# The last unit's scales shared by two engines, three signs and four schedules moved, in a gated cross-attention block

### What is the reference?

```python
x = x + tanh(g_xattn) * attention(layernorm(x), ctx, ctx)
h = layernorm(x)
# ffn: w_gate, w_up (2048, 512), w_down (512, 2048)
def h_bitlinear(x, w):
    xq = act_quant(fwht(x))      # round(x * 127/max|x|) / scale, per token
    wq = weight_quant(w)         # round(w / mean|w|) in -1, 0, 1, times mean|w|
    return xq @ wq.T
gate, up = h_bitlinear(h, w_gate), h_bitlinear(h, w_up)
x = x + tanh(g_ffn) * h_bitlinear(silu(gate) * up, w_down)
```

### What was edited?

In the last unit DVE scales pieces 0, 2, 4, 6 of Z and ACT pieces 1, 3, 5, 7; GpSimd's pieces are gone. Three outputs of the kept unit, where there were two, stand between these pieces. 11 of the kept unit's first 16 products stand ahead of the last transform instead of 8, and the transpose that opens the last chain stands after 11 products more instead of 24. The signs 21, 22 and 23 move from the end of the first unit to the gate and up of the second. In the two loop turns two roundings move ahead of the last two gates, and the second output behind the statistics of the next unit. Steps of the input quantisation move in all transforms that carry it. ACT's loop over two units is written out.

```diff
-        FIRST_TURN, FIRST_HAD, SECOND_TURN = (0, 3, 7, 10), (2, 6, 9, 12), (6, 10, 13, 16)
-        INPUT_PEAK, INPUT_ROUND = {3: 0, 7: 1, 10: 2, 13: 3}, {4: 0, 8: 1, 11: 2, 13: 3}
-        PEAKS = {5: 0, 6: 1, 9: 2, 12: 3}
+        FIRST_TURN, FIRST_HAD, SECOND_TURN = (0, 3, 6, 9), (2, 5, 8, 11), (6, 9, 12, 15)
+        INPUT_PEAK, INPUT_ROUND = {3: 0, 6: 1, 9: 2, 12: 3}, {4: 0, 7: 1, 10: 2, 13: 3}
+        PEAKS = {5: 0, 8: 1, 11: 2, 14: 3}
-        LAST_DVE, LAST_ACT, LAST_POOL = (0, 2), (1, 3, 6), (4, 5, 7)
-        KEPT_OUT = {1: 2, 4: 3}
+        LAST_DVE, LAST_ACT = (0, 2, 4, 6), (1, 3, 5, 7)
+        AHEAD = 11
+        KEPT_OUT = {1: 1, 3: 2, 5: 3}
+        SIGN_LAST = {3: 21, 5: 22, 7: 23}
...
-            pool.wait_ge(sem("c_sc"), NU)
-            for p in LAST_POOL:
-                z = Z[:, 8 * p:8 * p + 8, :]
-                sc = z_sc[:, 8 * p:8 * p + 8].unsqueeze(2).broadcast_to([P, 8, P])
-                pool.tensor_tensor(z, z, sc, ALU.mult).then_inc(sem("last_pool"), 1)
...
-            project_kept(0, 0, NC // 2)
+            project_kept(0, 0, AHEAD)
             transform(last_u, None)
-            project_kept(0, NC // 2, NC)
-            project_kept(1)
+            project_kept(0, AHEAD, NC)
+            project_kept(1, 0, 6)
             pe.wait_ge(sem("mz_done"), last_u.times(8, 9))
             pe.wait_ge(sem("y_low"), last_u.times(16, 16))
             pe.transpose(ps[0:NG, 4, 0:P], mz[:, :], ident_f[:, :]).then_inc(sem("c_t1"), 1)
-            project_kept(2, 0, NC // 2)
+            project_kept(1, 6, NC - 1)
             chain_back(last_u)
-            project_kept(2, NC // 2, NC)
+            project_kept(1, NC - 1, NC)
+            project_kept(2)
...
-                if ob >= 10:
+                if 10 <= ob < 15:
                     sign(2 * NGU + ob - 10)
-            for h in range(2 * NGU + 6, 2 * NCH):
-                sign(h)
-            with act.Fori(0, NU - 2) as i:
-                evacuate(Index(i, 0), Index(i, 1))
+            for u in range(NU - 2):
+                evacuate(Index(None, u), Index(None, u + 1))
                 for ob in range(NC):
-                    silu(Index(i, 1), ob)
-                apply(Index(i, 2), 0)
-                act.wait_ge(sem("d_done"), Index(i, 0).times(UB, UB))
+                    silu(Index(None, u + 1), ob)
+                    if u == 0 and ob in SIGN_LAST:
+                        sign(SIGN_LAST[ob])
+                apply(Index(None, u + 2), 0)
+                act.wait_ge(sem("d_done"), UB * (u + 1))
...
-            def gates_and_chain(u, prev):
+            def gates_and_chain(u, prev, more=False):
...
+                        if more and ob >= 14:
+                            rounding(prev, ob - 10)
...
-                gates_and_chain(Index(i, 1), Index(i, 0))
-                for p in range(4, 8):
-                    rounding(Index(i, 0), p)
+                gates_and_chain(Index(i, 1), Index(i, 0), more=True)
+                rounding(Index(i, 0), 6)
+                rounding(Index(i, 0), 7)
                 dve.wait_ge(sem("c_f"), Index(i, 0).times(1, 1))
                 output(Index(i, 0), 0)
                 front_statistics(Index(i, 2), 0)
                 front_statistics(Index(i, 2), 1)
-                output(Index(i, 0), 1)
                 front_statistics(Index(i, 2), 2)
                 front_statistics(Index(i, 2), 3)
+                output(Index(i, 0), 1)
...
             output(kept_u, 0, f_tok, KEPT_TO)
-            output(kept_u, 1, f_tok, KEPT_TO)
             chain_end(u, f_tok_last)
...
                 if p in LAST_ACT:
                     dve.wait_ge(sem("last_act"), LAST_ACT.index(p) + 1)
-                elif p in LAST_POOL:
-                    dve.wait_ge(sem("last_pool"), LAST_POOL.index(p) + 1)
```

### What does the profiler show before the change?

The page is one execution under the profiler, slowest core; times in us unless marked ns, Lnnn a source line. Parts: engine busy times, 40 slices in busy tenths (PEclk is TensorE's granted clock), DMA queues, the critical chain, the costliest instruction groups (busy, mean ns, idle before and its releaser), DMA issues.

```text
span 494.4 us, 9153 instructions
## 1 busy us (share of the span) xinstructions
PE 466.4 (94%) x3130; PEld 299.0 (60%) x3130; DVE 400.4 (81%) x769; ACT 278.4 (56%) x445; POOL 221.6 (45%) x316
## 2 busy tenths in 40 slices
PE   7999999999999999889899899899989999999957
PEld 7656566566566344378644578744558854488624
DVE  4889987897977669859899939998957988989771
ACT  4488886676867778886433147533216643367310
POOL 4254566898976444842009354005734202910310
PEclk9999999999999999999999999999999999999979
DMA  6999120011131040000102710100550100540077
GB/s 190 325 348 336 40 52 12 24 42 25 33 97 23 21 172 1 0 6 17 23 1 44 143 69 11 22 10 0 106 151 12 21 12 0 76 96 1 0 122 219
DMA packets 68182, 35.89 MB, mean 73 GB/s; under 512 B 50288, under 2 KB 62960, under 8 KB 68144
## 3 DMA queue, kind: packets, MB, share of 16 engines
q1 hardware_dynamic: 67728, 34.61, 27.6%
q10 hardware_dynamic: 416, 0.79, 0.5%
HBM read 19.26 MB, written 4.19 MB: 47 GB/s over the span
## 4 chain that ended last, share of the span: by engine, by line
PE 69%; DVE 18%; issue 6%; POOL 2%; ACT 2%; DMA 2%; SPq 1%; DVEq 0%; POOLq 0%; ACTq 0%
PE ps L830 19%; PE ps L605 10%; PE ps L588 8%; PE ps L631 6%; PE ps L879 6%; PE ps L858 5%; PE ps L648 4%; DVE y_split L1349 3%; DVE mz L1388 2%; PE ps L613 2%; PE ps L870 2%; PE ps L685 1%; DVE st L1165 1%; PE ps L872 1%; DVE f_max L1315 1%
## 5 line engine op out<-in xcount | busy, mean ns | idle before, releaser
L830 PE MATMUL ps<-wst 128*128 128x512 bf16 x512 | 113.2, 379 | 0.0
L1202 DVE TENSOR_REDUCE reg<-ps 128x4 f32<-128x512 f32 x128 | 82.0, 685 | 25.1 <-PE ps L605 24.6
L544 POOL TENSOR_TENSOR reg_rest<-reg_rest,z_sc 128x1024 f32<-128x1024 f32 x24 | 50.0, 2120 | 88.2 <-DVE z_sc L1412 88.2
L605 PE MATMUL ps<-reg 32*128 32x256 f32 x512 | 86.7, 400 | 0.9 <-DMA reg<-in_k_t 0.4
L952 ACT ACTIVATE reg<-ps 128x1024 f32<-128x1024 f32 x64 | 65.5, 1023 | 35.4 <-PE ps L613 35.2
L830 PEld LDWEIGHTS ps<-wst 128*128 128x128 bf16 x512 | 49.0, 98 | 59.9 <-DVE wst L1369 2.3
L1084 ACT ACTIVATE wst<-wst 128x512 f32<-128x512 f32 x64 | 40.2, 630 | 65.4 <-DVE wst L1369 65.4
L588 PE MATMUL ps<-reg 32*128 32x512 f32 x256 | 71.9, 639 | 0.0
L858 PE MATMUL ps<-had_f,wst 128*128 128x128 f32 x512 | 67.2, 276 | 1.9 <-DVE wst L1374 1.9
L858 PEld LDWEIGHTS ps<-had_f,wst 128*128 128x128 f32 x512 | 64.1, 191 | 5.5 <-DVE wst L1374 2.9
L605 PEld LDWEIGHTS ps<-reg 32*128 32x128 f32 x512 | 58.7, 184 | 6.0 <-issue 1.0
(11 more groups left out here) (165 smaller groups left out, 737.4 us busy)
## 6 DMA issues: line engine op xcount, KB each, us to landing
wst<-in_w SPq DMA_DIRECT2D x16, 512.0 KB, 8.5
reg<-in_w SPq DMA_DIRECT2D x8, 512.0 KB, 5.5
out<-x_all SPq DMA_DIRECT2D x16, 256.0 KB, 2.4
x_all<-in_x SPq DMA_DIRECT2D x3, 1024.0 KB, 9.3
reg<-in_k_t SPq DMA_DIRECT2D x32, 32.0 KB, 2.3
reg<-in_v SPq DMA_DIRECT2D x4, 256.0 KB, 3.8
x_all<-in_x ACTq DMA_DIRECT2D x1, 512.0 KB, 4.7
reg_rest<-reg SPq DMA_TRANSPOSE x20, 3.2
```

Of the source, the lines that this page charges most:

```text
L544: pool.tensor_tensor(z, z, sc, ALU.mult).then_inc(sem("z_scaled"), 1)
L605: last = pe.matmul(ps[:, row_banks(r) + m, 256 * g:256 * g + 256], q_t[n % 4][strip(i), P * h:P * h + P], kpad[n // CHUNK % 2][strip(i), n ...
L830: last = pe.matmul(ps[:, banks[ob % n], :], tern_gu[:, ob // 2, m, j, P * (ob % 2):P * (ob % 2) + P], q1_t[:, j, :], start=(j == 0), stop= ...
L1202: dve.tensor_reduce(neg_max[n % 2][:, g:g + 2, i + m, :], ps[:, row_banks(r) + m, :].rearrange("p (g a t) -> p g a t", g=2, a=2), AX_X, AL ...
```

### How long did it take before?

| What | Value |
|---|---|
| median of 3 runs | 496.57 us |
| the profiled execution's own time | 496.28 us |
| its span | 494.4 us |
| PE busy | 466.4 us (94%) |
| DVE busy | 400.4 us (81%) |
| ACT busy | 278.4 us (56%) |
| POOL busy | 221.6 us (45%) |
| share of the chain that ended last | PE 69%, DVE 18%, issue 6% |
| mean granted TensorE clock | 0.993 of full speed |

### What was predicted before the run?

The prediction took PE to bound the kernel nearly everywhere, except for a chain it awaits at the end. It summed 7.5 + 1.5 + 1 = 10 us, from 496.57 to about 486.8 us, range 484.0 to 490.5.

### Did it help?

New time over old: 0.9759, so faster.

The changed kernel took 484.75 us (median of 4 runs, 484.57 to 485.26) against 496.45 us for the kernel before on the same chip (4 runs, 496.25 to 497.99). The ratio is 0.9759, with a 95% interval of 0.9738 to 0.978: faster by 11.7 us. The profiled execution took 485.26 us, with a span of 483.5 us.

What follows compares the result with a forecast made beforehand.

Steps and rivals of the forecast that it cites:

- The end of the last unit: Last unit's end: earlier chain, faster scaling and rounding without GpSimd and a full clock, counted as 7.5 us gained.
- The place of the chain's transpose: Last unit: with 11 products ahead of the transpose instead of 24, the chain opens at about 459.2, some 2.2 us earlier.
- The clock: Last 64 products: with no gap the clock stays full and they take about 14 us, 1.5 us more gained.
- the last pieces would keep pace only just: Last unit's end: DVE and the transposes keep pace with PE only just, so 7.5 us is counted.
- faster pieces: Last unit: without GpSimd, first scaling, two roundings and ACT's small scalings end about 3.5 us after the scales, not 7.9: 4.4 us.
- the spread steps of the input: Three transforms: the spread input steps save perhaps 0.3 us in each, 1 us in total.
- The three signs: First transform: without the signs on ACT, the first evacuation and front chain start about 1.5 us sooner.
- The turn of the loop: Loop's turn: statistics end as before, roundings beside GpSimd cost more, the late second output offsets earlier transposes; zero gain.

### Why the prediction of 486.8 us held, and which terms were off

The change made the kernel 11.7 us faster, 496.45 to 484.75 us, where 10 us had been forecast (486.8 us, range 484.0 to 490.5). The largest cause is the end of the last unit. There TensorE (PE) makes the down products that were kept back from the third unit ("kept" products), and then the 64 of the last unit, once its hidden values are scaled, rounded and transposed. With everything that the change does there, and nothing else, the kernel took 489.98 us against 496.86: 6.9 us. The second cause is the new placing of the input's steps in the three transforms, 3.2 us alone (493.57 against 496.76 us).

- **The end of the last unit: the mechanism was right, the size nearly.** The prediction gave it 7.5 us and the run 6.9. It named two causes of one wait, the 5.71 us that PE stood idle before its last 64 products: GpSimd works beside VectorE (DVE), and the transpose that opens the chain of scales stands too late. The first was right: GpSimd's share of the scaling slowed DVE. With GpSimd's three pieces given to DVE and ScalarE (ACT), and nothing else changed, DVE's first scaling took 1.22 us instead of 2.83 and a rounding 0.69 instead of 2.29, and the kernel took 492.06 us against 496.76. The Trainium skill, SBUF — State Buffer, "Who interferes with whom", says that DVE and GpSimd share one pair of memory ports as an exclusive lock, and that a DVE instruction with two inputs in SBUF contends with a GpSimd one that reads SBUF. The scaling has two such inputs, and the trace agrees with its 2.83 us beside GpSimd and 1.22 us without. That the slowing of the rounding is the same lock is not shown; its two times are measured.
- **The place of the chain's transpose was right.** Behind 24 kept products it ran at 461.47 us though its maxima were ready at 459.04. With the new order of products and outputs alone it ran at 458.99 and the kernel took 494.15 us against 496.76, 2.6 us where 2.2 had been reckoned.
- **The clock was right.** In the kernel before, the mean granted clock was 0.77 of full speed from 465 to 480 us, a stretch that holds the idle time and the first of the last products. In the changed kernel it is 1.00 there, and the 64 products are busy for 3.62 + 10.58 = 14.20 us instead of 15.63, where about 14 had been forecast. The Trainium skill, TensorE: Matmul & The Clock Gate, "What's actually happening", says that idle time drops the clock to 1.2 GHz and that activity restores it; the first weight loads of the last products stood about 0.43 us apart in the kernel before, twice the 0.22 us of later ones, so the trace agrees.
- **That the last pieces would keep pace only just was right, but cost more than was taken off for it.** The three terms named for the end, 2.2 us for the earlier transpose, 4.4 us for faster pieces and 1.5 us for the clock, add to 8.1 us, and 7.5 were counted. One idle time of 1.08 us is left before the seventeenth of the last products, where PE waits for the second transposed pair. And with the end changed alone, the second rounding was over at 465.91 us instead of 472.46, 6.55 us earlier, but PE was busy with kept products and came to the last ones at 469.55 us instead of 475.56, 6.0 us earlier. With 1.4 us from the clock and 1.1 us for the new wait, that makes 6.3 us between the two traces; between the medians it was 6.9.
- **The step that failed: that the spread steps of the input save perhaps 0.3 us in each of three transforms, 1 us.** With these constants alone the kernel gained 3.2 us, about 1 us in each transform. The total wait of PE for the four results that its split, turns and rotations need went from 9.3 to 7.1 us, and its waits for the scales of an input piece vanished from the list of PE's waits. The prediction gave no reading for its 0.3 us. The first two transforms of the kernel before took 34.03 and 34.11 us with 31.09 us of PE busy in each, so at most 3 us in each were open to a better placing.
- **The three signs: 1.5 us was right for the middle of the kernel and wrong for its time.** With ACT's loop written out and the signs moved, and nothing else changed, PE went from the first transform to the kept products 1.47 us faster, but the kernel took 496.25 us against 496.76, 0.5 us. Only 1.06 us of the 1.47 fell in the first transform, where the prediction had put all of it. PE reached that transform 0.5 us later, for a reason that was not tested, which leaves 0.9 us, inside the interval of that measurement (0.1 to 1.2 us).
- **The turn of the loop: zero was near enough.** Alone it gave 496.38 us against 496.86, within its uncertainty; its trace has PE 0.6 us faster through the middle. Earlier roundings cut one wait of PE from 1.69 to 0.72 us and the late output put 0.78 us in, as foretold.

The four parts alone (6.9, 3.2, 0.5 and 0.5 us) add to 11.1 of the 11.7 us; the rest is less than the uncertainty of the larger parts. The traces give the same account. From the first transform to the kept products behind the last one, the changed kernel is 246.27 - 241.20 = 5.07 us faster, and the parts alone gained 3.06 (the steps), 1.47 (the signs with ACT's loop) and 0.63 us (the turn of the loop) there, 5.16 together. From there to the end it gained 6.30 us, and the change of the end alone 6.34. PE reached the first transform 0.47 us later. That makes the 10.9 us between the two spans, 494.4 and 483.5 us; the medians are 11.7 us apart.

That the forecast came so near is in part luck: terms too small by 2.2 us (the steps) and 0.5 us (the turn) stood beside terms too large by 0.6 us (the end) and 1.0 us (the signs). The sum itself, 496.57 - 10, is 486.57 us and not the 486.8 on record, and the measured 484.75 us lies only 0.75 us inside the lower end of the range.

### What carries over to other kernels?

When a chain ends in a wait of the bounding engine, ask of every engine on that chain who slows it down: here an engine given a share of the work made its neighbour 2.3 to 3.3 times slower on each piece and cost more than it brought. The places of side work at the fixed steps of a pipeline are worth a measurement of their own: here moving them alone brought 3.2 us, though which of the moves did it was not separated. Compare the stage's length with the bounding engine's busy time in it to see how much can be open at most, before calling it small. And check the parts of a change by the same stretch of several traces as well as by the whole time: kernels that leave a stretch alone agreed in it within 0.1 us here, while the whole time of one kernel spread by up to 2.4 us.

### What did the runs show that was not expected?

- In the two kernels with ACT written out, the changed one and that with the signs alone, the first large product on the keys started at 10.13 and 10.19 us; in the kernel before and in five others it started at 9.40 to 9.78 us, each time released by the keys' transfer. Both reached the first transform at 210.44 and 210.50 us, the others at 209.70 to 210.08. These are single traces, and why the transfer landed later was not tested.
- The time behind the idle wait varies with the clock: the same 64 products took 15.43 us in the kernel with the turn of the loop alone and 16.92 us in that with the signs alone, after idle times of 5.72 and 5.71 us. Over their 10 runs each, these two spread by 1.8 and 2.4 us; the three kernels in which that wait was gone or under 2 us spread by 0.4 to 0.7 us, over 4 runs each. But the kernel with the new steps alone, which kept the whole wait, spread by no more than 0.8 us over 4 runs, so that the wait makes the spread is not shown. Behind the wait of 1.60 us, with the scales shared by two engines alone, the clock stayed at 1.00, and behind that of 3.77 us, with the new order alone, it was 0.89 over 465 to 480 us.
- ACT's eight small scalings of a piece cost 9.49 us for 32, 0.30 us each, and ACT was through with its four pieces at 467.6 us in the changed kernel, while DVE, which also rounds all eight, ended at 470.65.
